# Decay rows broadcast to all partitions by DMA in place of pattern matmuls, in a recurrent layer with 64 pairs of heads

## What was changed

The prologue stores `cum` itself and its exponential `ecum`, one row of 1024 floats for each head. Per pair, SyncE broadcasts two rows of `cum` to 128 partitions (two loads of 512 KB, one for each half of the tokens) and the two rows of `ecum` to 64 partitions each (two loads of 256 KB) straight into `e2`. The pattern matmuls, the high and low parts, and the exponentials of L981 are gone. The loads stand in SyncE's list between the weight tiles.

```diff
@@ prologue
-            sp.wait_ge(s_da, 4)
-            sp.dma_start(d["hl"][0], chi[:, :].bitcast(F32)).then_inc(stored, 16)
-            sp.wait_ge(s_dv, 14)
-            sp.dma_start(d["hl"][1], clo[:, :].bitcast(F32)).then_inc(stored, 16)
+            sp.wait_ge(s_dv, 13)
+            sp.dma_start(d["cum"], cum[:, :]).then_inc(stored, 16)
+            sp.wait_ge(s_da, 4)
+            sp.dma_start(d["ecum"], ecum[:, :]).then_inc(stored, 16)
...
-            act.copy(chi[:, :], cum[:, :]).then_inc(s_da, 1)
+            act.activation(ecum[:, :], cum[:, :], ACT.Exp).then_inc(s_da, 1)
...
@@ main stage, SyncE
+            def load_cum(g, p):
+                for h in range(2):
+                    need(sp, decay, g, 4 * p - 2 + 2 * h)
+                    sp.dma_start(cb[:, :, sl(h)], d["cum"][bass.ds(g * GH + 2 * p, 2), sl(h)].unsqueeze(0)
+                                 .broadcast_to([P, 2, HALF])).then_inc(cum_in[h][0], 16)
+
+            def load_e(g, p):
+                need(sp, inter_scaled, g, 2 * p)
+                if p == 0:
+                    need(sp, out_made, g, 0)
+                for a in range(2):
+                    sp.dma_start(e2[a * HP:(a + 1) * HP, :, :].rearrange("p h t -> p (h t)"),
+                                 d["ecum"][bass.ds(g * GH + 2 * p + a, 1), :].broadcast_to([HP, L]))\
+                        .then_inc(e_in[0], 16)
...
-                for s in range(2):
-                    sp.dma_start(cg[s * GH:(s + 1) * GH, :].bitcast(F32), d["hl"][s, bass.ds(g * GH, GH), :])\
-                        .then_inc(sc_in[0], 16)
+                load_cum(g, 0)
                 sp.dma_start(dn[:, :, :], d["dn"][g]).then_inc(dn_in[0], 16)
                 load_w(g, 5)
...
                 sp.dma_start(ow[:, :, :], d["owt"][g]).then_inc(ow_in[0], 16)
-                for n in range(6, NT + AHEAD):
-                    load_w(g, n)
+                for p in range(NP):
+                    load_e(g, p)
+                    load_w(g, 6 + 2 * p)
+                    if p + 1 < NP:
+                        load_cum(g, p + 1)
+                        load_w(g, 7 + 2 * p)
@@ TensorE: spread_() and its calls are gone, and variance() waits for var_out in place of e_done
@@ ScalarE, decays()
-                need(act, spread, g, 4 * p + 2 * h + a + 1)
+                need(act, cum_in[h], g, 16 * (p + 1))
+                if p == 0:
+                    need(act, out_made, g, 0)
                 need(act, y_intra, g, 2 * p + h - 1)
-                cum = bank(spread_bank(a))
                 for c in range(CH):
-                    i = act.activation(lm[:, 2 * h + a, chunk(c)], cum[:, chunk(c)], ACT.Relu,
-                                       bias=sT[:, 0, h * CH + c, 2 * p + a:2 * p + a + 1], scale=-1.0)
+                    cc = h * CH + c
+                    i = act.activation(lm[:, 2 * h + a, chunk(c)], cb[:, a, chunk(cc)], ACT.Relu,
+                                       bias=sT[:, 0, cc, 2 * p + a:2 * p + a + 1], scale=-1.0)
                 did(i, lag)
-                need(act, inter_scaled, g, 2 * p + h - 1)
-                rows = slice(a * HP, (a + 1) * HP)
-                did(act.activation(e2[rows, h, :], cum[rows, :], ACT.Exp), e_done)
@@ VectorE, combine()
-                need(dve, e_done, g, 4 * p + 2 * h + 2, back)
+                need(dve, e_in, g, 32 * (p + 1), back)
```

More of the change, by code:

```diff
@@ L82, in prologue @@
         v, u, w1, lnw, d1, e0, rr = (sb(n, [P, L]) for n in ("dv", "du", "dw", "dln", "dd", "de", "dr"))
-        dt, cum = sb("dt", [P, L]), sb("cum", [P, L])
+        dt = sb("dt", [P, L])
         place = [c["late"]]
@@ L93, in late @@
             return t
-        chi, clo = late("chi", [P, L], F32R), late("clo", [P, L], F32R)
-        cdec = late("cdecp", [P, NC])
+        cum, ecum = late("cum", [P, L]), late("ecum", [P, L])
+        cdec = c["cdecp"]
         sT = late("sT", [P, G, 3, NC, GH])
@@ L106, in prologue @@
         sm, rs = sb("sm", [P, NC]), sb("rsm", [P, NC])
-        pick = sb("pick", [P, GH])
         s_x = [sem(f"x_loaded{m}") for m in range(NC)]
@@ L208, in _ @@
             pool.memset(c["ones"][:, :], 1.0).then_inc(s_const, 1)
-            pool.tensor_tensor(pick[:, :], ident[:, 0:GH], ident[:, GH:2 * GH], ALU.add).then_inc(s_const, 1)
-            pool.wait_ge(s_const, 16)
+            pool.wait_ge(s_const, 15)
             pool.affine_select(out=c["tri"][:, :], in_=c["tri"][:, :], compare_op=ALU.is_ge, fill=0.0, base=0,
                                pattern=[[1, P]], channel_multiplier=-1).then_inc(s_const, 1)
-            pool.tensor_copy(c["one_head"][:, :], pick[:, :]).then_inc(s_const, 1)
         @block.tensor
@@ L279, in T_ @@
                 if f == 0:
-                    pe.wait_ge(s_dv, 16)
+                    pe.wait_ge(s_dv, 14)
                     pe.wait_ge(s_da, 5)
@@ L344, in _ @@
             act.wait_ge(s_dv, 13)
-            act.copy(chi[:, :], cum[:, :]).then_inc(s_da, 1)
-            act.wait_ge(s_dv, 16)
+            act.activation(ecum[:, :], cum[:, :], ACT.Exp).then_inc(s_da, 1)
+            act.wait_ge(s_dv, 14)
             act.activation(d1[:, :], d1[:, :], ACT.Exp).then_inc(s_da, 1)
@@ L441, in _ @@
             link(dve.tensor_tensor_scan(cum[:, :], reset[:, :], w1[:, :], 0.0, ALU.mult, ALU.add))
-            dve.wait_ge(s_da, 4)
-            link(dve.tensor_tensor(clo[:, :], cum[:, :], chi[:, :], ALU.subtract))
-            link(dve.tensor_tensor(cum[:, :], chi[:, :], clo[:, :], ALU.add))
             cc = cum[:, :].rearrange("p (c t) -> p c t", t=CS)
@@ L495, in mixer @@
         (gT, gT_r), (ow, ow_r) = c["gT"], c["ow"]
-        ident, tri, ones, mhalf, one_head = (c[n] for n in ("ident", "tri", "ones", "mhalf", "one_head"))
+        ident, tri, ones, mhalf = (c[n] for n in ("ident", "tri", "ones", "mhalf"))
         cpar_b, cpar = c["cpar_b"], c["cpar"]
@@ L500, in mixer @@
         cdec = sb("cdecg", [P, NC, GH])
-        cg = sb("cg", [P, L], F32R)
+        cb = sb("cb", [P, 2, L])
         raw = sb("raw", [P, K - 1 + L])
@@ L531, in mixer @@
         w_hi, w_lo = sem("w_hi", NT, AHEAD), sem("w_lo", NT, AHEAD)
-        sc_in, dn_in, ow_in = sem("sc_in", 64), sem("dn_in", 16), sem("ow_in", 16)
+        sc_in, dn_in, ow_in = sem("sc_in", 32), sem("dn_in", 16), sem("ow_in", 16)
+        cum_in = [sem(f"cum_in{h}", 16 * NP) for h in range(2)]
+        e_in = sem("e_in", 32 * NP)
         ow_scaled = sem("ow_scaled", NP)
@@ L541, in mixer @@
         chunk_states, state_step = sem("chunk_states", 2 * NP), sem("state_step", 13 * NP)
-        spread, lag = sem("spread", 4 * NP), sem("lag", 4 * NP)
-        decay, e_done = sem("decay", 4 * NP), sem("e_done", 4 * NP)
+        lag, decay = sem("lag", 4 * NP), sem("decay", 4 * NP)
         m_done, m_done_pool = sem("m_done", 3 * NP), sem("m_done_pool", NP)
@@ L605, in g_low @@
             return gT_r[:, p, chunk(m)]
-        def spread_bank(a):
-            return 4 + a
         block = ctx.enter_context(nc.Block())
@@ L627, in group @@
                 if first:
-                    sp.wait_ge(const[0], 3)
+                    sp.wait_ge(const[0], 2)
                     sp.wait_ge(stored, 16 * (4 + NC))
@@ L671, in _ @@
             pool.memset(raw[:, 0:K - 1], 0.0).then_inc(const[0], 1)
-            pool.memset(cg[:, :].bitcast(F32), 0.0).then_inc(const[0], 1)
             pool.memset(oacc[:, :, :], 0.0).then_inc(const[0], 1)
@@ L732, in group @@
                 low(g, 5)
-                need(pool, sc_in, g, 64)
+                need(pool, sc_in, g, 32)
                 for p in range(NP):
@@ L787, in variance @@
                 need(pe, sq_added, g, 2 * NP, back)
-                need(pe, e_done, g, 4 * NP, back)
+                need(pe, var_out, g, 0, back)
                 for m in range(NC):
@@ L836, in turn_x @@
                 did(mm, x_turned)
[L838 to L845, removed]
             def states(g, p, h):
@@ L900, in group @@
                         output(g, m, 1)
-                spread_(g, 0, 0, 0)
-                spread_(g, 0, 0, 1)
                 project(g, 3, 0)
@@ L911, in group @@
                     if p:
-                        spread_(g, p, 0, 0)
-                        spread_(g, p, 0, 1)
                         intra(g, p - 1, 1)
@@ L916, in group @@
                     turn_x(g, p, 0)
-                    spread_(g, p, 1, 0)
                     project(g, 4 + 2 * p, 0)
-                    spread_(g, p, 1, 1)
                     turn_x(g, p, 1)
@@ L1058, in group @@
                     tanh_gate(g, 0, 1)
-                need(act, sc_in, g, 64)
+                need(act, sc_in, g, 32)
                 decays(g, 0, 0, 0)
@@ L1258, in group @@
                 silu_gate(g, 0, 1)
-                need(dve, sc_in, g, 64)
+                need(dve, sc_in, g, 32)
                 need(dve, dn_in, g, 16)
@@ L1285, in _ @@
             group(0, True)
-            dve.wait_ge(const[0], 3)
+            dve.wait_ge(const[0], 2)
```

(5 more changed lines are left out.)

## What the kernel has to compute

```python
dt = jax.nn.softplus(dt + dt_bias);  dA = dt * A
cum = jnp.cumsum(dA.reshape(b, nc, CS, H), axis=2)           # inside a chunk
Ldec = jnp.exp(cum[:, :, :, None, :] - cum[:, :, None, :, :])  # token i against token j
Ldec = jnp.where(mask[None, None, :, :, None], Ldec, 0.0)
scores = jnp.einsum('bcihn,bcjhn->bcijh', Cc, Bc) * Ldec * dtc[:, :, None, :, :]
y_intra = jnp.einsum('bcijh,bcjhp->bcihp', scores, xc)
...
y_inter = jnp.einsum('bcihn,bchpn->bcihp', Cc * jnp.exp(cum)[..., None], prev)
y = (y_intra + y_inter).reshape(b, l, H, P) + Dp[None, None, :, None] * x
```

## The kernel as it stood

| what | value |
|---|---|
| median of the runs | 1943.62 us |
| the profiled execution: span | 1944.6 us |
| TensorE matmul busy | 1775.9 us (91%) |
| VectorE busy | 1607.9 us (83%) |
| ScalarE busy | 1212.5 us (62%) |
| GpSimd busy | 1017.2 us (52%) |
| DMA moved | 76.28 MB, main queue 12.0% of 16 engines |
| pattern matmuls L844 | 256, median 396 ns each |
| factor exponentials L981 | 256, 151.7 us busy, 592 ns each |
| chain that ended last, by engine | PE 41%, DVE 34%, issue 11%, ACT 8% |

### Profiler output for the unedited kernel

How to read it: one execution, slowest core, us unless ns; L and a number is a source line. 1 busy time by engine, 2 the same in 40 slices (tenths; PEclk the granted TensorE clock), 3 DMA queues, 4 the chain that set the end, 5 groups by cost and what they waited for, 6 DMA issues and landing times.

```text
span 1944.6 us, 33017 instructions
## 1 busy us (share of the span) xinstructions
PE 1775.9 (91%) x10240; PEld 1464.8 (75%) x10240; DVE 1607.9 (83%) x2373; ACT 1212.5 (62%) x2607; POOL 1017.2 (52%) x657
## 2 busy tenths in 40 slices
PE   6799899999899889999899898999899998999878
PEld 6577777877787777877788777887778777787767
DVE  7679996799949998599986999589995999859994
ACT  3277773777637676477746676377664677457671
POOL 2236662466605665166633666156661566426664
PEclk9999999999999999999999999999999999999999
DMA  2410100200111000100001001110011100010003
GB/s 104 130 63 23 28 23 9 77 23 28 28 54 28 23 29 21 66 23 28 24 15 71 28 23 27 33 50 28 23 27 60 28 23 29 15 66 28 28 7 130
DMA packets 45083, 76.28 MB, mean 39 GB/s; under 512 B 16736, under 2 KB 18784, under 8 KB 43744
## 3 DMA queue, kind: packets, MB, share of 16 engines
q1 hardware_dynamic: 44896, 73.97, 12.0%
HBM read 67.14 MB, written 6.82 MB: 38 GB/s over the span
## 4 chain that ended last, share of the span: by engine, by line
PE 41%; DVE 34%; issue 11%; ACT 8%; DVEq 1%; POOL 0%; ACTq 0%; DMA 0%; POOLq 0%; SPq 0%
DVE acc L1114 18%; PE ps L781 16%; PE ps L809 13%; DVE prev L1172 6%; DVE lm L1181 5%; PE ps L857 3%; PE ps L844 3%; ACT lm L975 2%; ACT zb L967 2%; PE ps L835 2%; PE ps L881 2%; PE ps L870 1%; DVE ow_r L1204 1%; DVE gT_r L1210 1%; ACT wh L948 1%
## 5 line engine op out<-in xcount | busy, mean ns | idle before, releaser
L781 PE MATMUL ps<-xnT_hi,wh 128*128 128x512 f32 x1152 | 479.3, 416 | 25.1 <-issue 13.6
L1114 DVE SCALAR_TENSOR_TENSOR acc<-raw,cpar,acc 128x1024 f32<-128x1024 f32 x216 | 419.1, 1940 | 49.1 <-ACT acc L957 44.0
L781 PE MATMUL ps<-xnT_lo,wh 128*128 128x512 f32 x1152 | 455.7, 396 | 0.0
L781 PE MATMUL ps<-xnT_hi,wl 128*128 128x512 f32 x1152 | 455.4, 395 | 0.0
L698 POOL TENSOR_TENSOR gT<-y,zb 128x512 f32<-128x512 f32 x128 | 246.0, 1922 | 299.6 <-DVE y L1197 299.6
L975 ACT ACTIVATE lm<-ps,sTg 128x128 f32<-128x128 f32 x1024 | 290.9, 374 | 111.9 <-PE ps L844 110.5
L677 POOL TENSOR_TENSOR wl<-wraw,wh 128x512 fp32r<-128x512 f32 x144 | 252.0, 1750 | 152.9 <-ACT wh L948 152.9
L962 ACT ACTIVATE th<-acc 128x1024 f32<-128x1024 f32 x80 | 84.7, 1058 | 388.8 <-DVE acc L1114 388.8
L781 PEld LDWEIGHTS ps<-xnT_hi,wh 128*128 128x128 f32 x1152 | 220.3, 191 | 81.0 <-issue 27.8
L683 POOL TENSOR_TENSOR xdl<-xdt,sTg 128x512 f32<-128x512 f32 x128 | 137.4, 1073 | 266.4 <-DVE xdt L1153 266.4
L781 PEld LDWEIGHTS ps<-xnT_hi,wl 128*128 128x128 f32 x1152 | 219.8, 191 | 50.7
(11 more groups left out here) (220 smaller groups left out, 3309.9 us busy)
## 6 DMA issues: line engine op xcount, KB each, us to landing
wraw<-wt_in SPq DMA_DIRECT2D x147, 256.0 KB, 2.6
ow<-owt_in SPq DMA_DIRECT2D x8, 2048.0 KB, 7.4
xin<-x_in SPq DMA_DIRECT2D x8, 256.0 KB, 4.9
ffn_factor<-ff SPq DMA_DIRECT2D x8, 256.0 KB, 4.6
xc<-ffn_factor SPq DMA_DIRECT2D x8, 256.0 KB, 2.9
xc<-x_in SPq DMA_DIRECT2D x8, 256.0 KB, 3.0
out<-th SPq DMA_DIRECT2D x8, 256.0 KB, 2.0
token_scalars<-sT SPq DMA_DIRECT2D x1, 1536.0 KB, 5.7
```

The lines of the kernel that those rows point to most:

```text
L781: mm = pe.matmul(bank(h), wt[:, n % 3, k * P:(k + 1) * P], xt[:, k, sl(h)], start=i == 0, stop=i == 3 * KT - 1)
L1114: did(dve.scalar_tensor_tensor(acc[:, :], raw[:, K - 1 - k:K - 1 - k + L], par[:, K - 1 - k:K - k], acc[:, :], ALU.mult, ALU.add), conv)
```

## Expected

VectorE bounds the pair stage; the new loop of 12.1, 4.0 and 9.7 us makes 25.8 in place of 21.2, 258 us over 56 pairs. Less small gains, the loss is about 230 us: 2175 us expected, range 2100 to 2240.

## Measured

The edit cost 17.1% of the run time.

| | before | after |
|---|---|---|
| median of the runs | 1944.28 us (4 runs) | 2278.73 us (4 runs) |
| ratio | | 1.1715, 95% interval 1.1694 to 1.1736 |
| span of the profiled execution | 1944.6 us | 2277.2 us |
| TensorE / VectorE / ScalarE busy | 1775.9 / 1607.9 / 1212.5 us | 1833.1 / 1504.1 / 1127.6 us |

What follows compares the result with a forecast made beforehand.

Steps and rivals of the forecast that it cites:

- The DMA bandwidth is not the trouble.: On the DMA engines, 12% busy: the broadcasts' extra 96 MB or so would not be what costs time.
- The loop closes over multiply, weight load and ScalarE.: Pair stage: weight tile 6+2p waits behind exponential loads for VectorE's previous-pair multiply, and ScalarE needs it; 25.8 us a round.
- 12.1 us from the start of a convolution to the end of the multiply.: First term of the pair loop: convolution start to end of VectorE's first multiply of the pair before, 12.1 us.
- the shorter convolution: Pair stage: a convolution less disturbed by GpSimd would give back some tenths of a us per pair.
- An estimated 4.0 us from the multiply to the landing of the weight tile.: Second term of the pair loop: three loads of 256 KB, the last landing after an estimated 4.0 us.
- 9.7 us on ScalarE from the rounding to the last take of a projection.: Third term of the pair loop: ScalarE's rounding to last take, 11.8 us before, 9.7 without the exponentials.
- 25.8 us in place of 21.2, 56 times, 258 us in all.: Pair period in 7 of 8 pairs of 8 groups: some 4.6 us more each, 258 us together.
- 1 us back per group, from a first pair with no such wait.: First pair of each group: having no wait for the multiply, it gives perhaps 1 us back per group.
- The rival: Weight tile lands before ScalarE needs it; about 1 us a pair saved over 64 pairs, 1880 us; chance of faster 0.07.

## Looking back

### Why the prediction was wrong: the right loop, summed too short

**Main cause.** The load of a weight tile was put behind a load that waits for VectorE. SyncE issues in order, so the weight tile was issued only when VectorE's multiply by the exponentials, for the second half of the previous pair, was done. ScalarE needed the tile at the head of the pair, and everything else it had to do there stood behind it. With the weight load put ahead of the exponential loads, and nothing else changed, the kernel took 1869.31 us instead of 2278.73: 409 us less. One more run, with the weight load first but still waiting for that multiply, took 2137.57 us and splits them:

- the wait: 2137.57 - 1869.31 = 268 us;
- the two exponential loads between the wait and the weight tile: 2277.75 - 2137.57 = 140 us;
- what the change gains without these two costs: 1944.28 - 1869.31 = 75 us, or 32 us against the four lower runs of the kernel before (median 1901.25).

The three differences give 2277.75 - 1944.28 = 333 us by construction, so that they add up proves nothing. The two runs with the wait on the weight load are single ones, and 1869.31 us was measured on another chip than 2137.57 and 2277.75. The traces agree with the split: from rounding to rounding a pair took 26.95 us in the changed kernel, 24.47 with the weight load first behind the same wait, 19.83 with it free, and 21.19 before the change. From the end of the multiply to the rounding it was 5.52 us and 2.93 us in the first two, and in the last two the rounding came over 3 us before the multiply ended.

The Trainium skill, DMA: Bandwidth & Descriptors, section "Anatomy of one DMA — SWDGE (gpsimd) path", says that DMA engines do not wait on semaphores and that a wait is served on the issuing sequencer before dispatch. The trace agrees, for loads that SyncE issues: SyncE stood 660.3 us, in 56 waits, at the exponential load, with the weight load behind it.

**Step by step.** Means are over 48 pair periods, all that start at the second to the seventh pair of a group.

1. *The DMA bandwidth is not the trouble.* Right. With the weight load first, the main queue is at 30.3% and the kernel is fast.
2. *The loop closes over multiply, weight load and ScalarE.* Right: the chain after the change goes round exactly that way. ScalarE's rounding waited 600.1 us for its loads, 486 of them at the heads of pairs.
3. *12.1 us from the start of a convolution to the end of the multiply.* Too long by 1.0: 11.08 us on the mean, and 12.05 before the change. So the shorter convolution that the prediction supposed, at some tenths per pair, did come and was larger. What shortened it was not tested.
4. *An estimated 4.0 us from the multiply to the landing of the weight tile.* This is the term that failed: 5.52 us on the mean, which is 85 us over 56 pairs. The time to landing starts at the issue, and the issues themselves take time in SyncE's list. In one pair the two exponential loads held it for 0.48 and 0.47 us, some 1.4 us passed from the multiply's end to the issue of the weight tile, and its own flight was 4.14 us. The interpolation between one load of 256 KB and one of 2 MB counted the bytes of three loads and put the issues of the first two at nothing. With the tile issued directly after the wait it was 2.93 us.
5. *9.7 us on ScalarE from the rounding to the last take of a projection.* Too short: 10.26 us, or 31 us over 56 pairs. The exponentials did go, but four differences took 1.27 us where they took 1.14 before, now that they read the broadcast row in SBUF and not the spread row in PSUM; whether that is the reason was not tested.
6. *25.8 us in place of 21.2, 56 times, 258 us in all.* It was 26.95 in place of 21.19 in 48 periods. The 8 periods that start at the first pair of a group were shorter and grew by more, 22.62 in place of 15.93. Together they make 330 us.
7. *1 us back per group, from a first pair with no such wait.* It did not come. All that lies outside the 56 periods took 802.4 us where it took 800.0. The prediction took 28 us off its sum for this and for the shorter convolution, while the 56 periods, shorter convolution included, cost 72 us more than the sum. That put the time above 2240 us, where the range ended.

The rival, that the tile lands in time and the kernel comes to 1880 us, was wrong for the kernel as it is, and near for the kernel with the weight load put ahead, which took 1869.31 us.

**The clock was an effect.** TensorE's granted clock in two stretches of the pair stage, before and then after the change (columns: us, PE, PEld, DVE, ACT and POOL busy, PEclk, DMA share, GB/s):

```profile
1055.80:1182.80 127.00, 114.05 (x729) 94.55 (x725) 118.95 (x187) 94.47 (x217) 85.09 (x54) 0.99 0.08 24
```

```profile
1226.00:1361.00 135.00, 99.22 (x581) 81.12 (x580) 89.94 (x155) 72.25 (x160) 72.02 (x45) 0.87 0.26 79
```

It was 0.99, with the engine busy for 114.05 of 127.00 us, and then 0.87, busy for 99.22 of 135.00 us: part of the time it ran at 1.2 and not 2.4 GHz. With only the weight load moved it was 1.00 again, with the broadcasts still there. The Trainium skill, TensorE: Matmul & The Clock Gate, section "What's actually happening", says that a monitor gates the array's clock by how busy it has been recently. The trace agrees in direction. In the 48 periods, 1293.8 us in all, the chain after the change has only 7.0 us on TensorE, so there the lower clock can have cost next to nothing; what it cost between the groups' pair loops was not measured. It does cost where TensorE is on the chain: in the kernel before with the wait alone added, the 12 matmuls of a projection took 5.06 us at a granted clock of 0.50 and 2.75 us at 1.00.

### What to carry to other kernels

A queue that issues in order passes the wait of each load on to all loads behind it. Before putting a new load into such a list, ask what it waits for, and place behind it only what is needed later than that; here swapping two lines turned a loss of 334 us into a gain of 32 us or more. When a wait closes a loop over several engines, sum the loop and count each issue ahead of the needed load as well as the bytes.

### What the runs showed of the hardware

- Issuing a broadcast load of 64 partitions by 4 KB held SyncE for about 0.48 us (median of 128 issues: 479 ns).
- A broadcast of a row from HBM to 64 partitions landed in 4.1 us (256 KB), and one of two half rows to 128 partitions in 3.9 us (512 KB). Over 64 pairs they raised what the main queue moved from 73.97 to 173.60 MB. With the weight load first they landed in 4.0 and 4.9 us, a weight tile took 4.5 us where it took 2.6 before the change, and the kernel was still faster than before.
- Four differences of 128x128 on ScalarE took 1.27 us with their input in SBUF and about 1.14 us with it in PSUM; no run changed that alone.
- Twelve matmuls of 128x512 took 5.06 us at a granted clock of 0.50, right after TensorE had stood idle for 6.25 us, and 2.75 us at 1.00.
